# Second layer's segment maxima in a graph network: one pair of scans with a carry step at equal keys, and the keys turned ahead of the edge loop

## The chip, the cores and the metric

One of the eight cores of a Trainium2 chip runs the whole program. The metric is device time in microseconds, from the start to the end of one execution. Five engines work beside each other: TensorE (products and turnings of 128 x 128 tiles), VectorE, ScalarE, GpSimd (here it issues the indirect gathers) and SyncE (here it issues plain transfers).

## What is computed

Four layers of a graph network over 2048 nodes with 64 features and 65,536 edges that are sorted by target node. The change is in the second layer, an attention layer with 8 heads of 8 features:

```
m = leaky_relu(xl[src] + xr[dst] + e, 0.2)
logits = einsum('ehc,hc->eh', m, att[0])
mx = segment_max(logits, dst, num_segments=N)
ex = exp(logits - mx[dst])
denom = segment_sum(ex, dst, num_segments=N)
alpha = ex / (denom[dst] + 1e-16)
agg = segment_sum(alpha[:, :, None] * xl[src], dst, num_segments=N)
```

The change touches the line with `segment_max` and the exponent behind it: each edge needs, for each head, the largest logit among the edges with the same target.

## The kernel before

The program runs its layers one after the other: set-up of index tables, layer 0 (counts of edges in a dense matrix), layer 1 (called the second layer here, `l1` in the names), layers 2 and 3. No planner orders the instructions: each engine has its own written list, and semaphores join them. `done(eng, name, m)` waits until `m + 1` increments of a semaphore are there; `link` makes VectorE wait for its own last instruction; `steps` runs a body four times written out and then in a loop.

**The edge loop of the second layer** (the functions `step1`) takes 136 steps of 4 x 128 edges. In a step GpSimd issues gathers of the source nodes' rows (two or three; 374 in all) into one of four places; TensorE first turns the edge attributes (`turn_attrs`, L770), multiplies them (L777), and adds the target rows and those source rows that aren't gathered, by products with one-hot marks (L568, L582, L596). VectorE makes marks (L1427, L1437) and the logits (L1501, L1510, L1514, L1491); ScalarE makes other marks (`marks_T`, L1071 and L1075), copies the turned attributes (`attrs`, L1058) and the near source rows (`near1`, L983). SyncE then spills the step's source rows to memory (`keep`, L416). GpSimd may issue the gather of step q only when step q - 4 was spilled (L508). So the order on ScalarE at the loop's start is: attributes of step 0, marks of steps 0 and 1, then step by step.

**The maxima** (L1527 to L1592) follow the loop. The logits lie with 128 edges across the partitions. They are brought to a form in which each of the 128 partitions holds, for one head and one sixteenth of the edges, a row of TL = 4352 logits in the edges' order, beside the same row of keys (target numbers). VectorE writes keys (L1532) and logits (L1533) tile by tile; TensorE turns 34 tiles of each, four to a bank of its result memory and nine banks each (L813); ScalarE copies the banks out into `keyT` and `lgT` (L1096). VectorE then compares each key with its left neighbour (L1540) and makes a row `brk` that is 0 where they are equal and a very negative number where not (L1541). A scan "add `brk`, take the larger" to the right (L1545) and one to the left (L1549) give the maximum within each partition's row. The values at the ends of the 128 rows go to one partition by way of TensorE (`ends`, L821), small operations on one row find what each row must take over from its neighbours (L1558 to L1582), and TensorE spreads these carries back (L825, L1586). A second pair of scans, begun with the carries, gives the maxima of whole segments in every position. VectorE subtracts them in two halves (L1592), ScalarE takes the exponents (L1101), TensorE turns them back (L832), and ScalarE copies them to `lg` (L1106).

**The next loop** (`step1b`) adds up the weighted rows; it begins when all weights are in `lg` (`ex_out`).

## Time and profile before

| | us |
|---|---|
| median of 3 runs | 1772.85 |
| lowest and highest run | 1771.69, 1774.97 |
| profiled execution, its own time | 1773.18 |
| its span in the profile | 1771.4 |
| TensorE busy | 1451.2 (82%) |
| VectorE busy | 1309.5 (74%) |
| GpSimd busy | 788.4 (45%) |
| ScalarE busy | 590.5 (33%) |

The profile is one execution. The shares are means over stages that have different limits, so they say little on a change in one stage; that stage has to be read by itself. TensorE's and GpSimd's times are partly modelled. The second layer's edge loop lies from some 383 to 884 us of the span, the maxima from 884 to 957, the next loop behind that.

### The profile page before, as it was taken

To read this page: it belongs to the slowest core of one execution; us is meant where nothing else is said; L and a number is where in the kernel's file an instruction comes from. 1 tells how busy PE (TensorE), PEld (TensorE's weight loads), DVE (VectorE), ACT (ScalarE), POOL (GpSimd) and SP (SyncE) were. 2 spreads that over 40 slices of the span, in tenths; PEclk is the share of its full clock that TensorE was granted. 3 is DMA by queue.
4 is the path that set the end of the run, shared out by engine and by line. 5 is a ranking of instruction groups with operands and counts; after the bars stand their busy time and mean duration, and the time that the engine had idled before them with its cause. 6 is when DMAs were issued, how large, how long until landed. Compare 5 with 4: busy or idle time off the path is not lost.

```text
span 1771.4 us, 66175 instructions
## 1 busy us (share of the span) xinstructions
PE 1451.2 (82%) x22752; PEld 1173.8 (66%) x22754; DVE 1309.5 (74%) x3021; ACT 590.5 (33%) x1432; POOL 788.4 (45%) x797
## 2 busy tenths in 40 slices
PE   4766679948888888888725995799999999999786
PEld 2544432337777766667624995699999999999732
DVE  8566665268888888888888999777777777777702
ACT  1355530034444444444422221222322322322200
POOL 1000000027777777777600000477777777777200
PEclk8555569969999999999966998799999999999988
DMA  1000006225555545455401442344444444333130
GB/s 35 5 0 0 0 25 267 97 58 121 118 119 117 116 117 116 119 119 120 109 12 56 139 139 68 87 127 126 128 126 124 128 126 126 95 91 91 51 119 12
DMA packets 221525, 166.03 MB, mean 94 GB/s; under 512 B 121925, under 2 KB 207442, under 8 KB 220213
## 3 DMA queue, kind: packets, MB, share of 16 engines
q1 hardware_dynamic: 156293, 79.70, 16.1%
q10 hardware_dynamic: 40176, 46.88, 10.1%
q0 software_dynamic: 25024, 39.04, 9.0%
q8 instruction: 19, 0.31, 0.1%
q14 instruction: 13, 0.11, 0.0%
HBM read 127.11 MB, written 37.44 MB: 93 GB/s over the span
## 4 chain that ended last, share of the span: by engine, by line
PE 59%; DVE 14%; DMA 11%; issue 8%; POOL 3%; ACT 2%; SPq 2%; DVEq 0%; ACTq 0%; POOLq 0%
PE ps L582 16%; PE ps L912 9%; PE ps L568 6%; PE ps L847 6%; DMA adj<-xl_table,idx 5%; DMA xl_rows<-adj 4%; PE ps L953 3%; PE ps L877 3%; PE ps L705 3%; PE ps L721 3%; DVE low L1363 3%; POOL adj L511 3%; PE ps L731 2%; PE ps L777 2%; ACT adj L1012 2%
## 5 line engine op out<-in xcount | busy, mean ns | idle before, releaser
L511 POOL DMA_INDIRECT adj<-xl_table,idx x374 | 381.2, 1019 | 491.0 <-DMA idx<-srcI 379.1
L511 POOL DMA_INDIRECT adj<-a_table,idx x408 | 402.8, 987 | 375.2 <-DMA a_table<-adj 246.0
L582 PEld LDWEIGHTS ps<-low,adj 128*128 128x128 bf16 x13152 | 450.4, 98 | 67.6 <-issue 38.8
L582 PE MATMUL ps<-low,adj 128*128 128x64 bf16 x13152 | 483.7, 194 | 1.9 <-DVE adj L1427 0.5
L1427 DVE TENSOR_TENSOR adj<-low,adj 128x512 bf16<-128x512 f16 x1104 | 427.3, 418 | 3.4 <-DMA low<-step_ids 3.3
L568 PE MATMUL ps<-low 128*128 x3288 | 417.4, 207 | 7.5 <-DVEq L1641 7.5
L568 PEld LDWEIGHTS ps<-low 128*128 128x128 bf16 x3288 | 291.4, 99 | 12.5 <-issue 7.6
L912 PE MATMUL ps<-low 128*128 128x128 f32 x1088 | 245.8, 308 | 0.0
L1648 DVE TENSOR_TENSOR low<-ps,adj 128x384 f32<-128x384 f32 x136 | 75.8, 558 | 149.3 <-PE ps L877 149.3
L912 PEld LDWEIGHTS ps<-low 128*128 128x128 f32 x1088 | 164.0, 191 | 4.6 <-issue 0.2
L705 PE MATMUL ps<-low 128*128 128x128 bf16 x768 | 109.0, 295 | 65.8 <-issue 61.7
L1363 DVE TENSOR_TENSOR low<-low 128x2048 bf16<-128x2048 f16 x96 | 112.6, 1225 | 61.8 <-PE ps L705 61.6
L1444 DVE TENSOR_TENSOR low<-col_f,dstL 128x256 f32<-128x256 f32 (+1 forms) x340 | 150.0, 475 | 7.3 <-ACT adj L1106 7.0
L1134 ACT ACTIVATE low<-low 128x384 f32<-128x384 f32 x136 | 71.4, 525 | 227.4 <-DVE low L1648 227.4
L705 PEld LDWEIGHTS ps<-low 128*128 128x128 bf16 x768 | 87.1, 114 | 88.4 <-issue 83.8
L1012 ACT ACTIVATE adj<-ps (+1 forms) x97 | 99.5, 1025 | 80.2 <-PE ps L705 63.3
L983 ACT ACTIVATE adj<-ps 128x64 f32<-128x64 f32 (+1 forms) x136 | 32.2, 237 | 241.7 <-PE ps L582 110.2
L770 PE MATMUL ps<-ident,adj 128*64 128x128 f32 x138 | 38.3, 277 | 86.9 <-issue 58.8
L1075 ACT ACTIVATE low<-adj,ones 128x512 bf16<-128x512 bf16 x138 | 99.6, 722 | 10.7
L1501 DVE TENSOR_TENSOR low<-ps,adj 128x256 f32<-128x256 f32 x136 | 57.5, 423 | 61.5 <-DMA adj<-xl_table,idx 45.0
L1071 ACT ACTIVATE adj<-low,minus_p 128x512 bf16<-128x512 bf16 x138 | 98.9, 717 | 0.1
L777 PE MATMUL ps<-web,low 64*128 64x256 f32 x274 | 96.6, 433 | 0.2 <-issue 0.2
(320 smaller groups left out, 1843.7 us busy)
## 6 DMA issues: line engine op xcount, KB each, us to landing
low<-step_ids ACTq DMA_DIRECT2D x244, 160.0 KB
xl_rows<-adj SPq DMA_DIRECT2D x136, 128.0 KB
adj<-xl_rows SPq DMA_DIRECT2D x136, 128.0 KB, 2.1
adjacency<-adj SPq DMA_DIRECT2D x8, 2048.0 KB, 9.0
adj<-adjacency SPq DMA_DIRECT2D x96, 128.0 KB
low<-step_ids ACTq DMA_DIRECT2D x35, 192.0 KB
adj<-a_table,idx POOLq DMA_INDIRECT x408
adj<-xl_table,idx POOLq DMA_INDIRECT x374
```

Of the source, the lines that this page charges most:

```text
L511: pool.indirect_dma_start(dst(r, j), None, table[:, :], bass.IndirectOffsetOnAxis(idx[u][:, r * G + j:r * G + j + 1], 0)) \
L568: return pe.matmul(ga[s % SLOTS][:, j * width:(j + 1) * width], ohT[s % SLOTS][:, j * P:(j + 1) * P], table[:, part, :][:, bass.ds(places[ ...
L582: last = pe.matmul(kv[s % SLOTS][:, C:2 * C], ohS[s % SLOTS][:, b, :], table(part, b), start=b == 0 and part == 0, stop=b == NB - 1 and pa ...
L705: last = pe.matmul(flat[:, bass.ds(slots[u * STA + r], P)], ohA[u][:, 2 * e, :, j], ohA[u][:, 2 * e + 1, :, j], start=False, stop=True, sk ...
L777: pe.matmul(ga[s % SLOTS][:, 0:G * C], atT[s % SLOTS][:, :], web[:, :, :].rearrange("p j c -> p (j c)"), start=True, stop=False, skip_grou ...
L847: last = pe.matmul(acc[0:SUMW, bass.ds(here[j // DUO], P)], pay1b[s][:, j, 0:SUMW], oh1b[s][:, j, :], start=False, stop=True, skip_group_c ...
L912: last = pe.matmul(acc[:, bass.ds(known[s][j // DUO], P)], pay[s % SLOTS][:, j, :], oh[s % SLOTS][:, j, :], start=False, stop=True, skip_g ...
L1012: act.activation(rows_of[:, :, 0:PW * W8].rearrange("p i (w n) -> p w i n", n=W8), flat[:, bass.ds(src, PW * P)].rearrange("p (w i n) -> p ...
L1075: act.activation(ohT[s % SLOTS], apart, ACT.Relu, bias=ones[:, 0:1], scale=-1.0) \
L1363: v.tensor_tensor(ohA[u], ids[:, :, None, :].to_broadcast([P, 4, P, GA]), kcolA[:, None, :, :].to_broadcast([P, 4, P, GA]), ALU.is_equal) \
L1427: v.tensor_tensor(ohS[s % SLOTS][:, part, :], ids[:, None, :].to_broadcast([P, NB // CUTS, P]), node16[:, part, :], ALU.is_equal).then_inc ...
L1444: last = v.tensor_tensor(bufs[s % len(bufs)][:, a:a + n, :], col_f[:, None, 0:P].to_broadcast([P, n, P]), dstL[:, bass.ds(q * G + a, n)][: ...
```

## The change

Four things are done.

- The keys are copied, turned and put into `keyT` ahead of the edge loop, by way of the buffer `run` and four banks in rotation. On ScalarE the nine bank copies come behind the marks of steps 0 and 1, and the first copy of turned attributes behind them.
- Behind the loop the logits are added in two halves, and TensorE begins to turn them after the first. The comparison of keys waits for nothing any more.
- The second scan (to the left) reads what the first one made, so that one pair gives each position the maximum of its segment within the row. In place of the second pair of scans, two masks are made from the keys, 0 where a key equals the row's first (or last) key and very negative elsewhere, and a combined operation adds the carry to the mask and takes the larger of that and the maximum there.
- Carries, subtraction, exponents and turning back go in three parts (12, 12 and 10 tiles).

The diff, cut to what is spoken of:

```diff
@@ constants
-EXT = KG // 2
+HALF_KG = KG // 2
+PART = 12
+NPART = -(-KG // PART)
@@ TensorE, ahead of the edge loop
+            def turn_bank(bank, at_, by_tile, k):
+
+                for j in range(min(4, KG - k)):
+                    last = pe.transpose(ps[:, at_, j * P:(j + 1) * P], by_tile[:, (k + j) * P:(k + j + 1) * P], ident[:, :])
+                last.then_inc(S("bank_in"), 1)
+            wait_next("l1_keys")
+            for bank, k in enumerate(range(0, KG, 4)):
+                done(pe, "bank_out", bank - 4)
+                turn_bank(bank, 4 + bank % 4, run, k)
+            done(pe, "bank_out", NKB - 1)
@@ TensorE, behind the edge loop
-            bank = 0
-            for by_tile, made in ((brk, "l1_keys"), (run, "l1_logits")):
-                wait_next(made)
-                for k in range(0, KG, 4):
-                    done(pe, "bank_out", bank - 8)
-                    for j in range(min(4, KG - k)):
-                        last = pe.transpose(ps[:, bank % 8, j * P:(j + 1) * P], by_tile[:, (k + j) * P:(k + j + 1) * P],
-                                            ident[:, :])
-                    last.then_inc(S("bank_in"), 1)
-                    bank += 1
+            for n, k in enumerate(range(0, KG, 4)):
+                pe.wait_ge(S("l1_logits"), 1 if k + 4 <= HALF_KG else 2)
+                if n == 8:
+                    done(pe, "bank_out", NKB)
+                turn_bank(NKB + n, n % 8, run, k)
...
-                done(pe, "ex_made", min(k + 3, KG - 1) // EXT)
+                done(pe, "ex_made", k // PART)
@@ ScalarE, ahead of the edge loop
-            attrs(0, 0)
             for q in range(2):
                 marks_T(q, q, 0)
+            act.wait_ge(S("xl_out"), 16)
+            for bank, k in enumerate(range(0, KG, 4)):
+                done(act, "bank_in", bank)
+                w = min(4, KG - k)
+                act.activation(keyT[:, k * P:(k + w) * P], ps[:, 4 + bank % 4, 0:w * P], ACT.Copy).then_inc(S("bank_out"), 1)
+            attrs(0, 0)
             steps(act, step1)
@@ ScalarE, behind the edge loop
-            for k in range(0, KG, EXT):
+            for n, k in enumerate(range(0, KG, 4)):
+                done(act, "bank_in", NKB + n)
...
+            def exponent(m):
+                part = slice(m * PART * P, min((m + 1) * PART, KG) * P)
                 wait_next("shift_made")
...
+                act.activation(lgT[:, part], lgT[:, part], ACT.Exp).then_inc(S("ex_made"), 1)
...
+            def keep_weights(m):
+                for n in range(m * PART // 4, min((m + 1) * PART // 4, NKB)):
+                    done(act, "ex_in", n)
...
+            exponent(0)
+            for m in range(1, NPART):
+                exponent(m)
+                keep_weights(m - 1)
+            keep_weights(NPART - 1)
@@ VectorE, ahead of the edge loop
+            v.tensor_copy(by_tile(run[:, :]), by_group(dstK[:, 0:NQ * G])).then_inc(S("l1_keys"), 1)
@@ VectorE, behind the edge loop
-            v.tensor_copy(by_tile(brk[:, 0:TL]), by_group(dstK[:, 0:NQ * G])).then_inc(S("l1_keys"), 1)
-            v.tensor_tensor(by_tile(run[:, :]), lg[:, :].rearrange("p (g k h) -> p g k h", g=NG, h=H1),
-                            by_group(pen[:, 0:NQ * G]), ALU.add).then_inc(S("l1_logits"), 1)
+            for a, b in ((0, HALF_KG), (HALF_KG, KG)):
+                v.tensor_tensor(by_tile(run[:, :])[:, :, a:b, :],
+                                lg[:, :].rearrange("p (g k h) -> p g k h", g=NG, h=H1)[:, :, a:b, :],
+                                by_group(pen[:, 0:NQ * G])[:, :, a:b, :], ALU.add).then_inc(S("l1_logits"), 1)
...
-            scan_right(lgT[:, :], -BIG)
+            ahead = low[:, 0:TL]
+            link(v.tensor_tensor_scan(out=ahead, data0=brk[:, 0:TL], data1=lgT[:, :], initial=-BIG, op0=ALU.add, op1=ALU.max))
+            link(v.tensor_tensor_scan(out=run[:, ::-1], data0=brk[:, 1:TL + 1][:, ::-1], data1=ahead[:, ::-1],
+                                      initial=-BIG, op0=ALU.add, op1=ALU.max))
             v.tensor_copy(ends[:, 0:1], run[:, TL - 1:TL])
+            v.tensor_copy(ends[:, 1:2], run[:, 0:1])
             v.tensor_copy(ends[:, 2:3], keyT[:, 0:1])
             link(v.tensor_copy(ends[:, 3:4], keyT[:, TL - 1:TL]))
-            scan_left(lgT[:, :], -BIG)
-            v.tensor_copy(ends[:, 1:2], run[:, 0:1]).then_inc(S("ends_made"), 1)
+            v.sem_inc(S("ends_made"), 1)
+            apart = (ahead, brk[:, 0:TL])
+            for e in range(2):
+                v.tensor_scalar(apart[e], keyT[:, :], ends[:, 2 + e:3 + e], -BIG, ALU.not_equal, ALU.mult)
...
-            scan_right(lgT[:, :], carry[:, 0:1], out=keyT)
-            scan_left(keyT[:, :], carry[:, 1:2])
-            for k in range(0, KG, EXT):
-                part = slice(k * P, (k + EXT) * P)
+            for m in range(NPART):
+                part = slice(m * PART * P, min((m + 1) * PART, KG) * P)
+                for e in range(2):
+                    link(v.scalar_tensor_tensor(out=run[:, part], in0=apart[e][:, part], scalar=carry[:, e:e + 1],
+                                                in1=run[:, part], op0=ALU.add, op1=ALU.max))
                 v.tensor_tensor(lgT[:, part], lgT[:, part], run[:, part], ALU.subtract).then_inc(S("shift_made"), 1)
```

The first place is ScalarE's list at the start of the edge loop, from the last of four loads of ids to the first copy of near rows: L1058 copies turned attributes, L1071 and L1075 make marks, L983 copies near rows. Before:

```order
L976 DMA low<-step_ids 128x768
L1058 ACTIVATE low<-ps 64x128 [waits l1_tr]
L1071 ACTIVATE adj<-low,minus_p 128x512 [waits l1_ids0]
L1075 ACTIVATE low<-adj,ones 128x512 [waits l1_apart]
L1071 ACTIVATE adj<-low,minus_p 128x512 [waits l1_ohT,l1_ids1]
L1075 ACTIVATE low<-adj,ones 128x512 [waits l1_apart]
L1058 ACTIVATE low<-ps 64x128 [waits l1_tr]
L976 DMA low<-step_ids 128x640 [waits l1_ohS,l1_ohT]
L983 ACTIVATE adj<-ps 128x64 [waits l1_near_ps]
```

With the change (L1079 and L1083 are the marks, L1099 the bank copies, L1066 the attributes, L991 the near rows):

```order
L984 DMA low<-step_ids 128x768
L1079 ACTIVATE adj<-low,minus_p 128x512 [waits l1_ids0]
L1083 ACTIVATE low<-adj,ones 128x512 [waits l1_apart]
L1079 ACTIVATE adj<-low,minus_p 128x512 [waits l1_ohT,l1_ids1]
L1083 ACTIVATE low<-adj,ones 128x512 [waits l1_apart]
L1099 ACTIVATE adj<-ps 128x512 [waits bank_in,xl_out]
L1099 ACTIVATE adj<-ps 128x512 [waits bank_in] x7
L1099 ACTIVATE adj<-ps 128x256 [waits bank_in]
L1066 ACTIVATE low<-ps 64x128 [waits l1_tr] x2
L984 DMA low<-step_ids 128x640 [waits l1_ohS,l1_ohT]
L991 ACTIVATE adj<-ps 128x64 [waits l1_near_ps]
```

Nine copies stand between the marks and the first attributes, which stood ahead of the marks.

The second place is VectorE's list from the carries (a copy out of TensorE's result memory) to the start of the next loop. A scan is printed as SCALAR_TENSOR_TENSOR of 4352 columns. Before:

```order
L1586 COPY carry<-ps 128x1 [waits carry_ps]
L1586 COPY carry<-ps 128x1
L1545 SCALAR_TENSOR_TENSOR adj<-adj,carry 128x4352 [waits vector_chain]
L1549 SCALAR_TENSOR_TENSOR adj<-adj,carry 128x4352 [waits vector_chain]
L1592 TENSOR_TENSOR adj<-adj 128x2176 [waits vector_chain]
L1592 TENSOR_TENSOR adj<-adj 128x2176
L1596 MEMSET adj 128x4 x2
L1444 TENSOR_TENSOR low<-col_f,dstL 128x512 [waits ex_out]
```

With the change (L1609 are the combined operations, L1611 the subtractions):

```order
L1604 COPY carry<-ps 128x1
L1609 SCALAR_TENSOR_TENSOR adj<-low,carry,adj 128x1536 [waits vector_chain]
L1609 SCALAR_TENSOR_TENSOR adj<-adj,carry 128x1536 [waits vector_chain]
L1611 TENSOR_TENSOR adj<-adj 128x1536 [waits vector_chain]
L1609 SCALAR_TENSOR_TENSOR adj<-low,carry,adj 128x1536
L1609 SCALAR_TENSOR_TENSOR adj<-adj,carry 128x1536 [waits vector_chain]
L1611 TENSOR_TENSOR adj<-adj 128x1536 [waits vector_chain]
L1609 SCALAR_TENSOR_TENSOR adj<-low,carry,adj 128x1280
L1609 SCALAR_TENSOR_TENSOR adj<-adj,carry 128x1280 [waits vector_chain]
L1611 TENSOR_TENSOR adj<-adj 128x1280 [waits vector_chain]
L1615 MEMSET adj 128x4 x2
L1461 TENSOR_TENSOR low<-col_f,dstL 128x512 [waits ex_out]
```

Two scans over whole rows and two subtractions of halves became six combined operations and three subtractions of parts.

## Rows read from the trace of the kernel before

**Rows 1.** The page, costliest groups: GpSimd's gathers of the second layer.

```profile
L511 POOL DMA_INDIRECT adj<-xl_table,idx x374 | 381.2, 1019 | 491.0 <-DMA idx<-srcI 379.1
```

**Rows 2.** Timeline of GpSimd: its first and its twelfth gather of the loop.

```profile
382.74 1.11 POOL L511 DMA_INDIRECT adj<-xl_table,idx  x1 [377.25 <-DMA idx<-srcI]
...
397.14 1.02 POOL L511 DMA_INDIRECT adj<-xl_table,idx  x1 [0.30 <-issue]
```

**Rows 3.** Stretches: the maxima, and part of the next loop; first line the columns.

```profile
core 0: us, PE busy (x) PEld busy (x) DVE busy (x) ACT busy (x) POOL busy (x), PEclk, DMA share, GB/s
...
884.00:962.00 78.00, 22.38 (x131) 20.09 (x132) 65.18 (x46) 19.48 (x35) 0.00 (x0) 0.61 0.05 17
962.00:1100.00 138.00, 126.20 (x1093) 118.41 (x1091) 133.74 (x277) 33.58 (x137) 0.00 (x0) 0.97 0.42 124
```

**Rows 4.** Timeline of the maxima: start, duration, engine, line, idle before.

```profile
883.76 2.43 DVE L1532 COPY adj<-dstK 128x4352 f32<-128x4352 f32 x1
...
886.33 9.28 PE L813 MATMUL ps<-ident,adj 128*128 128x128 f32 x68 [4.17 <-DVE adj L1532]
...
892.75 4.69 DVE L1540 TENSOR_TENSOR adj<-adj 128x4351 f32<-128x4351 f32 x1 [1.96 <-issue]
...
897.47 2.43 DVE L1541 TENSOR_SCALAR adj<-adj 128x4351 f32<-128x4351 f32 x1
899.93 9.23 DVE L1545 TENSOR_TENSOR_SCAN adj<-adj 128x4352 f32<-128x4352 f32 x1
...
918.97 1.87 PE L821 MATMUL ps<-ident,ends 128*1 128x128 f32 x8 [23.35 <-DVE ends L1556]
920.87 0.87 DVE L1561 COPY xT<-ps 1x128 f32<-1x128 f32 x4 [1.96 <-PE ps L821]
...
927.03 9.29 DVE L1545 TENSOR_TENSOR_SCAN adj<-adj,carry 128x4352 f32<-128x4352 f32 x1
...
945.67 4.76 DVE L1592 TENSOR_TENSOR adj<-adj 128x2176 f32<-128x2176 f32 x2
...
950.47 2.02 ACT L1101 ACTIVATE adj<-adj 128x2176 f32<-128x2176 f32 x1 [0.32 <-DVE adj L1592]
...
955.60 1.85 ACT L1106 ACTIVATE adj<-ps 128x512 f32<-128x512 f32 x4 [0.24 <-PE ps L832]
```

**Rows 5.** VectorE's groups by shape: a combined operation, and a column scalar.

```profile
L1622 DVE SCALAR_TENSOR_TENSOR h<-h,x 128x1024 f32<-128x1024 f32 x1 | 1.2, 1226 | 0.0
...
L1251 DVE TENSOR_SCALAR adj<-adj 128x280 f32<-128x280 f32 x2 | 0.6, 364 | 0.0
```

**Rows 6.** Timeline of the start of the edge loop.

```profile
373.06 0.69 DVE L1482 TENSOR_TENSOR adj<-ps,low 128x512 f32<-128x512 f32 x1 [4.00 <-ACT low L1045]
...
383.57 2.77 DVE L1427 TENSOR_TENSOR adj<-low,adj 128x512 bf16<-128x512 f16 x8 [3.27 <-DMA low<-step_ids]
...
385.66 0.39 PE L770 MATMUL ps<-ident,adj 128*64 128x128 f32 x1 [10.93 <-DMA adj<-in_edge_attr_dram]
...
386.26 0.71 ACT L1071 ACTIVATE adj<-low,minus_p 128x512 bf16<-128x512 bf16 x1
...
386.94 1.19 PE L777 MATMUL ps<-web,low 64*128 64x256 f32 x2 [0.23 <-issue]
...
388.57 0.72 ACT L1075 ACTIVATE low<-adj,ones 128x512 bf16<-128x512 bf16 x1
...
391.48 0.22 ACT L983 ACTIVATE adj<-ps 128x64 f32<-128x64 f32 x1 [2.03 <-PE ps L582]
...
391.79 0.37 SPq L323 DMA_DIRECT2D xl_rows<-adj  x1
...
391.83 0.87 PE L777 MATMUL ps<-web,low 64*128 64x256 f32 x2
...
394.60 0.22 ACT L983 ACTIVATE adj<-ps 128x64 f32<-128x64 f32 x1 [1.31 <-PE ps L582]
```

**Rows 7.** Chain of waits in the edge loop: longest and shortest spill.

```profile
433.85 3.67 DMA xl_rows<-adj
...
678.96 1.69 DMA xl_rows<-adj
```

More of the change, by code:

```diff
@@ L805, in _ @@
             done(pe, "l1_near", NQ - 1)
-            bank = 0
-            for by_tile, made in ((brk, "l1_keys"), (run, "l1_logits")):
-                wait_next(made)
-                for k in range(0, KG, 4):
-                    done(pe, "bank_out", bank - 8)
-                    for j in range(min(4, KG - k)):
-                        last = pe.transpose(ps[:, bank % 8, j * P:(j + 1) * P], by_tile[:, (k + j) * P:(k + j + 1) * P],
-                                            ident[:, :])
-                    last.then_inc(S("bank_in"), 1)
-                    bank += 1
+            for n, k in enumerate(range(0, KG, 4)):
[3 more added lines that the diff above has]
+                turn_bank(NKB + n, n % 8, run, k)
             wait_next("ends_made")
-            done(pe, "bank_out", bank - 1)
+            done(pe, "bank_out", 2 * NKB - 1)
             for k in range(4):
@@ L1090, in _ @@
                 act.wait_ge(S(f"l1_ids{s}"), 16 * NQ // GS + 16)
-            bank = 0
-            for dst in (keyT, lgT):
-                for k in range(0, KG, 4):
-                    done(act, "bank_in", bank)
-                    n = min(4, KG - k)
-                    act.activation(dst[:, k * P:(k + n) * P], ps[:, bank % 8, 0:n * P], ACT.Copy) \
-                        .then_inc(S("bank_out"), 1)
-                    bank += 1
-            for k in range(0, KG, EXT):
-                wait_next("shift_made")
-                act.activation(lgT[:, k * P:(k + EXT) * P], lgT[:, k * P:(k + EXT) * P], ACT.Exp) \
-                    .then_inc(S("ex_made"), 1)
-            for n, k in enumerate(range(0, KG, 4)):
-                done(act, "ex_in", n)
-                w = min(4, KG - k)
-                act.activation(lg[:, :].rearrange("p (g k h) -> p k g h", g=NG, h=H1)[:, k:k + w, :, :],
-                               ps[:, n % 8, 0:w * P].rearrange("p (k g h) -> p k g h", k=w, h=H1), ACT.Copy) \
-                    .then_inc(S("ex_out"), 1)
+            for n, k in enumerate(range(0, KG, 4)):
+                done(act, "bank_in", NKB + n)
+                w = min(4, KG - k)
+                act.activation(lgT[:, k * P:(k + w) * P], ps[:, n % 8, 0:w * P], ACT.Copy).then_inc(S("bank_out"), 1)
+            def exponent(m):
+                part = slice(m * PART * P, min((m + 1) * PART, KG) * P)
+                wait_next("shift_made")
+                act.activation(lgT[:, part], lgT[:, part], ACT.Exp).then_inc(S("ex_made"), 1)
+            def keep_weights(m):
+                for n in range(m * PART // 4, min((m + 1) * PART // 4, NKB)):
+                    done(act, "ex_in", n)
+                    k, w = 4 * n, min(4, KG - 4 * n)
+                    act.activation(lg[:, :].rearrange("p (g k h) -> p k g h", g=NG, h=H1)[:, k:k + w, :, :],
+                                   ps[:, n % 8, 0:w * P].rearrange("p (k g h) -> p k g h", k=w, h=H1), ACT.Copy) \
+                        .then_inc(S("ex_out"), 1)
+            exponent(0)
[3 more added lines that the diff above has]
+            keep_weights(NPART - 1)
             def weights1b(q, s, i):
@@ L1476, in _, with by_group, by_tile @@
                                         scalar=float(P), in1=part_f[:, :, None].to_broadcast([P, NB, P]), op0=ALU.mult, op1=ALU.add))
+            def by_group(t):
+                return t.rearrange("p (g k) -> p g k", g=NG)[:, :, :, None].to_broadcast([P, NG, KG, H1])
+            def by_tile(t):
+                return t.rearrange("p (k g h) -> p g k h", g=NG, h=H1)
+            v.tensor_copy(by_tile(run[:, :]), by_group(dstK[:, 0:NQ * G])).then_inc(S("l1_keys"), 1)
             for k in range(4):
```

10 lines of the change are left out of this document (removed).

## The prediction

> **What bounds the kernel now.** I read the costliest groups first, then the stage of the change by stretches, then two timelines: the start of the second layer's edge loop and the stretch behind it. The reader is to see in the first view that GpSimd issues 374 gathers for that loop, 1.019 us each, and that of its 491.0 us of idle time 379.1 come before the first one [rows 1]. The remaining 111.9 us are 374 pauses of 0.30, so from 382.74 on it issues without a longer pause [rows 1, 2]: the loop runs at GpSimd's pace. In the stretches, GpSimd is at rest from 884 to 962 us, VectorE is busy 65.18 of 78 us there at a granted TensorE clock of 0.61, and the loop behind it has VectorE busy 133.74 of 138 us [rows 3]. So a microsecond of VectorE's chain between 884 and 957 that goes is a microsecond of the end, and the loop behind only moves. In the loop itself a delay costs what GpSimd is made to wait and nothing else.
>
> **The stretch behind the loop, part by part.** All from one timeline [rows 4].
>
> *Keys and addition.* Before: 883.76 (copy of the keys) to 899.93 (first scan), 16.17 us; in them the copy of 2.43 and an idle 1.96 in which the key banks are still on their way. After: two halves of the addition, 2176 columns each; the pair of subtractions at 945.67 has that shape and took 4.76. Then comparison and scaling as before, 892.75 to 899.93, 7.18. Sum 11.94, **4.2 us less**. The logits are turned beside it: 34 tiles at the pace of the 68 at 886.33 (9.28 / 68 = 0.137 us) are 4.7 us from the first half on, and VectorE needs them some 9.5 us after it. If TensorE took twice as long, 9.3, the cover would be just used up and nothing yet lost.
>
> *First two scans.* Two full scans remain (9.23 each); the second reads the first's result, which costs no more. The four small copies stand behind them instead of around them. **0**; bounds 0.3 either way.
>
> *Masks.* Before, VectorE waits from 918.97 to 920.87 for TensorE to turn the ends, 1.90 us. After, it makes two masks of 4352 columns in that time. The nearest row is the scaling of 4351 columns at 897.47, 2.43; a scalar read from a column is new at this size. The form with one took 0.364 us at 280 columns [rows 5]: the 0.16 us fixed and 0.06 for the column, both found below, and 280 columns at the scaling's 0.54 ns give 0.37, at the comparison's 1.04 ns 0.51, so it keeps the fast rate; a scan with the carry column costs 0.06 more than one without (9.29 against 9.23). 2 x 2.49 = 5.0, less 0.1 of overlap, less the 1.90 wait: **3.0 us more**. Lowest bound 2.8 (2.43 each, no column price); highest 7.5 (each at the comparison's 4.69).
>
> *Work on one row.* 920.87 to 927.03, 6.16, unchanged.
>
> *Carries and subtraction.* Before: 927.03 to 945.67 + 4.76 = 950.43, 23.40 us: two more scans, two subtractions. After: three parts of 1536, 1536 and 1280 columns, two combined operations (add the carry, take the larger) and a subtraction each. Two-source rows give the price: 1.226 us for 1024 columns [rows 5], 4.69 for 4351, so 1.04 ns per column and 0.16 per instruction; 1536 columns 1.76, 1280 columns 1.49, with the carry column 0.06 more. 2 x 1.82 + 1.76 = 5.40, twice, and 2 x 1.55 + 1.49 = 4.59: 15.4. **8.0 us less.** Lower bound of the new price: the same rows. Upper: the scan's 9.29 for 4352, which would make the six combined operations 18.6 instead of 9.9; the 1024-column row is itself such a combined operation, so I take its price.
>
> That small instructions pay a fixed price speaks against cutting the tail in three; the 0.16 above holds it. The Trainium skill, page "VectorE: DVE Perf Modes", section on the TRN2 errata, puts the fixed part of a VectorE instruction from SBUF at 58 cycles of 0.96 GHz in its table, 0.06 us. By that figure (an estimate from the page) the nine parts and two masks would be 1.1 us shorter and the time 1762.1; the rows' 0.16 stands.
>
> *Exponents and turning back.* Before: 950.43 to 955.60 + 1.85 = 957.45, 7.02 us, since half of the exponents (2.02) and most of the nine copies came last. After, behind the last subtraction: the exponents of 1280 columns, 1.2 to 1.3; then ScalarE has the second part's three copies and the third's three left, at 0.48 each (four took 1.85), 2.8; 0.2 for handing over. 4.3, **2.7 us less**. TensorE's ten last tiles, 1.4 us at 0.137 and 2.7 at half that pace, lie beside the second part's copies and the first of the third's.
>
> Sum of the stretch: -4.2 + 3.0 - 8.0 - 2.7 = **-11.9 us**.
>
> **The start of the loop.** The keys are now turned here. VectorE's copy (2.43) fits in the 4.00 us it waited before 373.06 [rows 6]; nothing is behind it in that time. If that cover were gone, it would be at most 2.43 on the tables. TensorE is idle for 10.93 us before its first attribute turn at 385.66, and turns the first four banks in it. ScalarE is the difficulty: its two pairs of marks come first, and they need the first ids, which VectorE's row shows there at 383.57. Marks took 386.26 to 389.29, 3.03 us, so they end at 386.6 and the nine bank copies start. At ScalarE's 0.48 they end at 390.9; if TensorE sets the pace of the 18 tiles left, at twice 0.137 each, at 392.6. TensorE waits for the last one before its first attribute turn; from there to the first product of the loop it was 1.28 (385.66 to 386.94), and from that to ScalarE's copy of the near rows 4.54 the first time and 2.77 the second (391.83 to 394.60). So that copy, at 391.48 before, comes at 395.0 to 398.4. I take 396.2, 4.7 later: TensorE has then turned tiles for 5 us, so the second step's pace is the nearer one.
>
> Behind it wait, in order, the first spill (SP, 391.79 before) and GpSimd's twelfth gather (397.14), which needs that spill landed. ScalarE's later marks and id loads move too, but their waits are on this same step. Spills took 1.69 to 3.67 us to land in the chain [rows 7], so the first one was there at 393.5 to 395.5, against 396.84 when GpSimd could use it: 1.4 to 3.4 us to spare, middle 2.4. The stall is 4.7 - 2.4 = **2.3 us more**; bounds 0.1 (3.5 late, 3.4 to spare) and 5.5 (6.9 late, 1.4 to spare). The fifteenth gather and later ones have the stall itself as new room, so one stall is all, and GpSimd, which has no idle time to give, doesn't win it back.
>
> Total -11.9 + 2.3 = -9.6. The sum stands against the profiled execution, 1773.18; the median shown is 1772.85, 0.33 below, and 9.6 less than it is 1763.25, rounded **1763.2 us**.
>
> **Rivals.**
> 1. *The start is hidden.* Marks or banks are quicker, or spills land early, and GpSimd doesn't wait: 1761.0. For it: the room of 1.4 to 3.4 us. Against: ScalarE's order, which puts nine copies before the first attribute copy.
> 2. *The whole delay passes.* If TensorE and not GpSimd set the loop's pace, 4.7 would reach the end: 1765.7. For it: the chain of waits follows TensorE through the first steps. Against: 374 pauses of 0.30 and none longer [rows 1, 2].
> 3. *The masks run at one column per cycle*: 7.5 instead of 3.0, 1767.7. Against: the row at 897.47.
> 4. *Slower: the banks go one at a time.* Four tiles at half pace 1.1, copy 0.5, two hand-overs of 0.3 (the pause before each gather [rows 2]): 2.2 per bank, nine are 19.8 instead of 5.1. GpSimd then stands 2.3 + 14.7 = 17.0 us, more than the 11.9 saved: 1777.9. It decides from a stall of 15.4 us on. For it: each bank does wait for a copy. Against: it is the copy four banks back, and half of the banks are turned before ScalarE starts.
> 5. *The comparison doesn't run beside the turning*, since something else holds the new first scan until the logits are copied: up to the 4.7 us of turning come back on the path, 1767.9. Against: the cover worked out above, 4.7 us needed of 9.5.
>
> **How the numbers follow.** Forecast 0.62, rival 1 0.13, rival 2 0.12, rival 3 0.06, rival 4 0.03, rival 5 0.04. The range takes in the stall's bounds (1761.1 to 1766.5), a little under rival 1 for the small terms, and reaches to rivals 3 and 5: 1760.0 to 1768.0. Masks at the high price and a full stall together (1770) and rival 4 stay out. 0.2% of this kernel, 3.5 us, is about what a measurement can tell from no change. All cases but rival 4 and the far ends of 3 and 5 are below 1769.3: faster 0.94, same 0.03, slower 0.03.
>
> **What would show it.** In the changed profile: the first scan about 12 us behind the last logits reduction; masks near 2.5 us each, and VectorE not waiting for the turned ends; combined operations of 1.8 and 1.55; the weights done some 4.3 us behind the last subtraction; at the start a single pause of GpSimd of about 2 us before its twelfth gather, the near copy at about 396 and the last gather about 2 us later than before. The prediction is wrong if GpSimd pauses again in later rounds, if the masks take over 4 us, or if VectorE idles before the first scan.

## The result and the profile after

The changed kernel takes 1764.78 us (median of 12 runs, 1761.3 to 1770.3), the kernel before, on the same chip, 1774.88 us (12 runs, 1770.77 to 1777.22). The ratio is 0.9955, with a 95% interval of 0.9944 to 0.9966: some 8 us less, 0.45%; the two medians by themselves lie 10.1 apart. The profiled execution took 1764.96 us with a span of 1763.2, 8.2 less than the span before. Cut at three instants that both kernels have, it splits like this (us):

| part | before | after | difference |
|---|---|---|---|
| start to first gather of the loop | 382.74 | 381.20 | -1.5 |
| first gather to first copy or addition behind the loop | 501.02 | 504.78 | +3.8 |
| from there to the next loop's first operation | 73.73 | 61.31 | -12.4 |
| from there to the end | 813.9 | 815.9 | +2.0 |

The last part runs the same work in both kernels; the first holds VectorE's copy of the keys and the turning of four banks now, both in idle time. Over all profiles of this study, with the keys moved or not, the two came out between 380.0 and 383.0, and between 813.5 and 820.0, so their differences here are within what single executions differ by. The two in the middle are the change.

**The stretch of the maxima.** The timeline of VectorE, with TensorE's turning of the ends and ScalarE's last copies among it (start, duration, engine, line, idle time before), answers to [rows 4]:

```profile
885.98 4.76 DVE L1552 TENSOR_TENSOR adj<-adj,pen 128x2176 f32<-128x2176 f32 x2
890.67 4.68 DVE L1560 TENSOR_TENSOR adj<-adj 128x4351 f32<-128x4351 f32 x1
...
897.85 9.22 DVE L1564 TENSOR_TENSOR_SCAN low<-adj 128x4352 f32<-128x4352 f32 x1
907.11 9.22 DVE L1565 TENSOR_TENSOR_SCAN adj<-adj,low 128x4352 f32<-128x4352 f32 x1
...
916.82 1.86 PE L829 MATMUL ps<-ident,ends 128*1 128x128 f32 x8 [22.70 <-DVEq L1571]
916.85 2.49 DVE L1574 TENSOR_SCALAR low<-adj,ends 128x4352 f32<-128x4352 f32 x1
919.25 2.48 DVE L1574 TENSOR_SCALAR adj<-adj,ends 128x4352 f32<-128x4352 f32 x1
921.65 0.87 DVE L1579 COPY xT<-ps 1x128 f32<-1x128 f32 x4
...
927.82 1.82 DVE L1609 SCALAR_TENSOR_TENSOR adj<-low,carry,adj 128x1536 f32<-128x1536 f32 x1
...
941.75 1.49 DVE L1611 TENSOR_TENSOR adj<-adj 128x1280 f32<-128x1280 f32 x1
...
944.45 2.80 ACT L1118 ACTIVATE adj<-ps 128x512 f32<-128x512 f32 x6
947.29 0.69 DVE L1461 TENSOR_TENSOR low<-col_f,dstL 128x512 f32<-128x512 f32 x1 [4.02 <-ACT adj L1118]
```

VectorE has no idle time from the additions to the ends. The two masks stand beside TensorE's 1.86 us, where it idled 1.96 before, and last 3 us longer than that wait did. Two scans and two subtractions have become nine operations of 1.5 to 1.8 us.

**The start of the loop.** GpSimd's timeline, where before every pause was 0.30 [rows 2]; lines with a pause of 0.30 are left out behind the first:

```profile
381.20 1.11 POOL L513 DMA_INDIRECT adj<-xl_table,idx  x1 [375.71 <-DMA idx<-srcI]
...
396.74 0.94 POOL L513 DMA_INDIRECT adj<-xl_table,idx  x1 [1.87 <-DMA xl_rows<-adj]
...
401.14 1.10 POOL L513 DMA_INDIRECT adj<-xl_table,idx  x1 [0.70 <-issue]
...
427.49 1.22 POOL L513 DMA_INDIRECT adj<-xl_table,idx  x1 [1.58 <-DMA xl_rows<-adj]
```

There are three pauses, not one: before the 12th, the 15th and the 34th gather. Above the usual 0.30 each they are 1.57, 0.40 and 1.28, 3.25 in sum, and the last gather is issued 497.11 us after the first, 3.15 later than before (493.96). These gathers need the first, second and ninth spill (for the second pause the profile names no releaser). SyncE's issues of those three, and of the ninth in the kernel before:

```profile
393.94 0.37 SPq L325 DMA_DIRECT2D xl_rows<-adj  x1
...
397.20 0.36 SPq L325 DMA_DIRECT2D xl_rows<-adj  x1
...
423.15 0.39 SPq L325 DMA_DIRECT2D xl_rows<-adj  x1
```

```profile
419.09 1.15 SPq L323 DMA_DIRECT2D xl_rows<-adj  x1
```

From the issue of the spill to the gather it was 2.80, 3.94 and 4.34 us. Counted from the first gather, the first spill is issued 3.7 us later than before and the ninth 5.6 later (41.95 against 36.35).

ScalarE and TensorE at the start of the loop (answering to [rows 6]):

```profile
384.92 3.23 ACT L1099 ACTIVATE adj<-ps 128x512 f32<-128x512 f32 x6
...
393.62 0.22 ACT L991 ACTIVATE adj<-ps 128x64 f32<-128x64 f32 x1 [2.43 <-PE ps L584]
```

```profile
385.55 4.10 PE L797 MATMUL ps<-ident,adj 128*128 128x128 f32 x18 [10.53 <-ACT adj L1099]
...
391.04 0.69 PE L779 MATMUL ps<-web,low 64*128 64x256 f32 x2
```

The copy of the first near rows follows the end of the loop's first step on TensorE. It comes 12.42 us behind the first gather, where it came 8.74 behind it before: 3.7 later.

### The profile page after: what moved, and what is told of

Same layout as the page of the kernel before. It is cut to its first block, busy times and chain, and to the rows that moved or that the text cites. A ratio compares the mean times of both kernels' runs of the same rounds, so it can differ in the third digit from the quotient of the medians.

```text
span 1763.2 us, 66185 instructions
## 1 busy us (share of the span) xinstructions
PE 1456.9 (83%) x22752; PEld 1179.1 (67%) x22754; DVE 1304.3 (74%) x3029; ACT 591.4 (34%) x1433; POOL 785.6 (45%) x797
## 4 chain that ended last, share of the span: by engine, by line
PE 70%; DVE 14%; issue 7%; DMA 4%; ACT 3%; SPq 1%; POOL 1%; DVEq 0%; ACTq 0%; POOLq 0%
PE ps L584 21%; PE ps L920 9%; PE ps L570 7%; PE ps L855 6%; PE ps L779 4%; PE ps L961 3%; PE ps L885 3%; PE ps L723 3%; PE ps L707 3%; DVE low L1380 3%; PE ps L598 2%; DMA adj<-xl_table,idx 2%; PE ps L733 2%; ACT adj L1020 2%; DMA xl_rows<-adj 1%
## 5 line engine op out<-in xcount | busy, mean ns | idle before, releaser
L513 POOL DMA_INDIRECT adj<-xl_table,idx x374 | 381.3, 1020 | 492.6 <-DMA idx<-srcI 377.5
L570 PEld LDWEIGHTS ps<-low 128*128 128x128 bf16 x3288 | 291.7, 99 | 12.4 <-issue 7.6
L991 ACT ACTIVATE adj<-ps 128x64 f32<-128x64 f32 (+1 forms) x136 | 32.2, 237 | 242.9 <-PE ps L584 119.1
L1083 ACT ACTIVATE low<-adj,ones 128x512 bf16<-128x512 bf16 x138 | 99.6, 722 | 10.7
L1079 ACT ACTIVATE adj<-low,minus_p 128x512 bf16<-128x512 bf16 x138 | 98.9, 717 | 2.6 <-DMA low<-step_ids 2.5
```

The costliest lines, as they stand in the source:

```text
L513: pool.indirect_dma_start(dst(r, j), None, table[:, :], bass.IndirectOffsetOnAxis(idx[u][:, r * G + j:r * G + j + 1], 0)) \
L570: return pe.matmul(ga[s % SLOTS][:, j * width:(j + 1) * width], ohT[s % SLOTS][:, j * P:(j + 1) * P], table[:, part, :][:, bass.ds(places[ ...
L1083: act.activation(ohT[s % SLOTS], apart, ACT.Relu, bias=ones[:, 0:1], scale=-1.0) \
```

## The experiments

Ratios are to the kernel before on the same chip (its medians lay between 1772.83 and 1774.88), medians of 12 runs where no number stands beside them; the last two kernels were run once, beside one run of the kernel before (1770.67). All kernels were profiled once; "loop" is the time from the first gather to the first operation behind the loop, "stretch" from there to the next loop's first operation, "near" from the first gather to the first near copy; the pauses are GpSimd's, those over 0.36 us, 0.30 of each being usual ("net" is without it). Two runs of one kernel showed what a single profile of the loop can tell: 501.63 and 504.62 us without a pause in either, the 374 gathers lasting 382.1 and 384.5 us in sum. Pauses are therefore compared, and loops only beside the mean gather.

| kernel | median us | ratio to before, interval | loop | near | pauses over 0.36 | mean gather | stretch |
|---|---|---|---|---|---|---|---|
| before | 1774.88 | | 501.02 | 8.74 | none | 1.019 | 73.73 |
| changed | 1764.78 | 0.9955, 0.9944 to 0.9966 | 504.78 | 12.42 | 1.87, 0.70, 1.58 | 1.020 | 61.31 |
| tail alone | 1766.64 | 0.9966, 0.9952 to 0.998 | 498.76 | 9.23 | none | 1.013 | 65.76 |
| keys alone | 1773.3 | 1.0005, 0.9989 to 1.0022 | 502.42 | 12.43 | 1.81, 0.72, 1.12 | 1.015 | 69.21 |
| copies first | 1766.12 | 0.9956, 0.9944 to 0.9969 | 507.98 | 12.56 | 1.72, 0.57, 1.86 | 1.030 | 61.55 |
| lighter TensorE | 1767.94 | 0.9973, 0.9959 to 0.9987 | 504.83 | 12.42 | 1.82, 0.61 | 1.024 | 61.31 |
| one part | 1772.93 | 0.9989, 0.9974 to 1.0004 | 508.1 | 14.49 | 3.68, 1.32, 0.72, 0.77, 2.13 | 1.020 | 67.06 |
| five parts | 1767.8 | 0.997, 0.9956 to 0.9984 | 504.24 | 12.42 | 1.80, 1.14 | 1.023 | 61.11 |
| marks on VectorE | 1761.56 (6 runs) | 0.9937, 0.9919 to 0.9955 | 501.63 | 10.05 | none | 1.022 | 61.31 |
| the same again | 1764.3 (8 runs) | 0.9944, 0.9924 to 0.9965 | 504.62 | 10.06 | none | 1.028 | 61.53 |
| comparison early | 1766.76 | 0.9969, 0.9956 to 0.9982 | 508.15 | 10.09 | none, one gather of 7.00 | 1.038 | 58.42 |
| in eight pieces | 1765.63 (6 runs) | 0.9941, 0.9922 to 0.996 | 505.52 | 8.33 | none | 1.029 | 59.74 |
| comparison alone early | 1764.37 (1 run) | 0.9964 | 507.15 | 10.00 | none, one gather of 5.24 | 1.036 | 59.20 |
| scaling whole early | 1763.08 (1 run) | 0.9957 | 504.07 | 10.08 | none, one gather of 2.91 | 1.027 | 58.64 |

### Each half of the change alone

Tail alone: keys are copied and turned behind the loop again, all that follows stays as changed.

```diff
 TensorE, ahead of the loop
-            wait_next("l1_keys")
-            for bank, k in enumerate(range(0, KG, 4)):
-                done(pe, "bank_out", bank - 4)
-                turn_bank(bank, 4 + bank % 4, run, k)
 VectorE, behind the loop
+            v.tensor_copy(by_tile(brk[:, 0:TL]), by_group(dstK[:, 0:NQ * G])).then_inc(S("l1_keys"), 1)
```

> The changed kernel with the keys turned behind the edge loop again, as in the kernel before (copy, addition, turning and comparison in the old order); the pair of scans, the masks and the three parts stay. Two theories on the edge loop, whose length I take from the first gather to the addition behind it (before 501.0 us, changed 504.8): ROOM says that GpSimd paces it and a late start costs only what exceeds some 2.4 us of room; WHOLE says that TensorE paces it as much and the start's whole delay (the first near copy 3.7 us later, counted from the first gather) reaches the end. Both expect here the loop at 501.0 +- 1, since the start is the old one, and the stretch of the maxima at 65.5 us (changed 61.3, plus 4.2 for copy and wait): 0.4 us above the changed kernel, 8.2 below the kernel before.

Keys alone: the keys turned ahead of the loop and the addition in halves, but two pairs of scans, two halves of subtraction and exponents as before.

```diff
-            for m in range(NPART):
-                part = slice(m * PART * P, min((m + 1) * PART, KG) * P)
...
+            scan_right(lgT[:, :], carry[:, 0:1], out=keyT)
+            scan_left(keyT[:, :], carry[:, 1:2])
+            for k in range(0, KG, EXT):
+                part = slice(k * P, (k + EXT) * P)
```

> The kernel before with the move of the keys alone (keys turned ahead of the loop, addition in two halves), old scans and old tail. Stretch of the maxima 73.7 - 4.2 = 69.5 us, loop 504.8 +- 1 under both ROOM and WHOLE: 0.4 us below the kernel before, so the move by itself is worth nothing that a measurement can tell. If the loop comes out at 501, the longer loop of the changed kernel is chance and not the start.

The stretches are as expected, 65.76 and 69.21: 8.0 of the 12.4 us come from the tail, 4.5 from the keys. But the keys alone leave the time as it was, 1.0005, since the same three pauses come with them (net 2.75 us); the tail alone has no pause and about 0.34%. What the move of the keys takes from the stretch it mostly gives back at the start of the loop; the changed kernel's interval overlaps that of the tail alone too, so no time shows that the move of the keys gains anything.

### Where the late start comes from, and who sets the pace

Two theories stand in the expectations: ROOM, that GpSimd sets the loop's pace and a late start costs only what exceeds some 2.4 us of room, and WHOLE, that TensorE sets it as much, so that all of a delay passes to the end.

Copies first: the nine bank copies ahead of ScalarE's first marks instead of behind them.

```diff
-            for q in range(2):
-                marks_T(q, q, 0)
             act.wait_ge(S("xl_out"), 16)
...
+            for q in range(2):
+                marks_T(q, q, 0)
             attrs(0, 0)
```

> The changed kernel with ScalarE's nine key copies ahead of its first two pairs of marks, so that they fill its wait for the ids. Near copy of step 0 at 9.7 us behind the first gather (before 8.7, changed 12.4). ROOM: no pause of GpSimd over 0.4 us, loop 501.0, time 3.8 us below the changed kernel. WHOLE: loop 502.0, time 2.8 below.

A miss. TensorE had its first product sooner (7.99 us behind the first gather instead of 9.84), and yet the near copy came at 12.56. The stretches of this kernel (first line the columns; the second stretch is the loop's first step on TensorE) show at what clock that step ran:

```profile
core 0: us, PE busy (x) PEld busy (x) DVE busy (x) ACT busy (x) POOL busy (x), PEclk, DMA share, GB/s
384.55:388.64 4.09, 1.07 (x5) 0.32 (x3) 0.00 (x0) 3.86 (x8) 3.04 (x4) 0.50 0.27 39
388.64:393.20 4.56, 4.54 (x62) 3.72 (x62) 0.00 (x0) 0.11 (x1) 3.57 (x4) 0.50 0.28 68
```

and the same two of the changed kernel:

```profile
385.55:391.04 5.49, 4.71 (x21) 3.96 (x21) 0.00 (x0) 4.29 (x10) 4.27 (x5) 0.52 0.24 39
391.04:393.60 2.56, 2.55 (x62) 2.10 (x62) 0.00 (x0) 0.16 (x1) 1.95 (x3) 1.00 0.51 93
```

The 62 matmuls of the step ran at a granted clock of 0.50 (1.2 GHz) for 4.56 us there, and at 1.00 for 2.56 us here. That the step ran fast in the changed kernel is not owed to the turning of the keys ahead of it. Stretches on both sides of the rise, in the changed kernel and then in the kernel before:

```profile
389.80:390.70 0.90, 0.42 (x2) 0.26 (x2) 0.00 (x0) 0.34 (x2) 0.59 (x2) 0.50 0.08 18
390.90:391.80 0.90, 0.76 (x7) 0.43 (x8) 0.00 (x0) 0.30 (x2) 0.59 (x2) 1.00 0.00 0
```

```profile
391.20:392.10 0.90, 0.83 (x7) 0.48 (x5) 0.31 (x1) 0.62 (x2) 0.60 (x2) 0.50 0.18 61
392.30:393.20 0.90, 0.90 (x22) 0.57 (x20) 0.90 (x4) 0.81 (x3) 0.59 (x2) 1.00 0.51 159
```

The rise lies 9.5 to 9.7 us behind the first gather in the changed kernel and 9.4 to 9.6 behind it in the kernel before, where no keys are turned there; the tail alone, without them too, has it at 9.4 to 9.6. The step of the changed kernel began at 9.84, just behind it, because it was late; that of the kernel before began at 4.20 and ran at 0.50. With the copies first TensorE had rested 2.39 us for ScalarE's marks ahead of the step, and the clock still stood at 0.50 when the step ended, 12.55 us behind the first gather. Whether the rest put the rise off is not shown.

Lighter TensorE: leaves out the third part of the table, 16 of the 48 products of near rows of every fourth step, so that its sums lack that part. It asks whether TensorE's lateness reaches the end of the loop.

```diff
-                    for part in range(3):
+                    for part in range(2):
```

> The changed kernel without the lowest third of the products for the second near row in every fourth step: 16 of 48 products left out, so the smallest part of those rows is missing in the result. 48 took 1.40 us, so a round of four steps has 0.47 us less of TensorE's work, 34 rounds 15.9. ROOM (GpSimd paces): loop within 2 us of 504.8. WHOLE (TensorE paces): loop up to 16 us shorter, at least 6.

The loop did not change: 504.83, with the gathers 1.9 us longer in sum (383.2 against 381.3) and 1.42 us less of pauses, where TensorE's pace would have made it 6 to 16 us shorter. So GpSimd sets the pace. The first two pauses stand, the third is gone. That alone does not tell what made the third: with five parts (below), whose loop is the changed kernel's, it is missing too, where the second pause was 0.44 longer and gather 34, at 45.65, came 3.97 us behind its spill's issue. The spill tells it. With fewer products the ninth was issued here:

```profile
420.68 0.87 SPq L325 DMA_DIRECT2D xl_rows<-adj  x1
```

That is 39.43 us behind the first gather instead of 41.95, and gather 34, at 45.25, had not to wait for it. In the changed kernel the near copy of the ninth step comes at 40.42, 35.52 before: TensorE was still late there, and its lateness is in the third pause.

One part: carries, subtraction and exponents in one piece of 34 tiles, which should cost nothing at the start.

```diff
-PART = 12
+PART = 36
```

> The changed kernel with carries, subtraction, exponents and turning back in one part of 34 tiles instead of three. Carries and subtraction 2 x 4.75 + 4.69 = 14.2 us (changed 15.4), but behind them all exponents (3.8) and 34 tiles with nine copies (6.5 to 7) instead of 4.05: stretch of the maxima 66.8 us against 61.3, time 5.5 us above the changed kernel. If the three parts bought nothing, it would be 1.2 below.

The stretch came out at 67.06 as expected, 5.75 more than in three parts. The start came out otherwise: in this execution TensorE's first step ran at 0.50, the near copy came at 14.49, and GpSimd paused five times, 7.1 us net of 0.30 each. The second step ran at 0.50 too (4.49 us), so that its near copy came 7.5 us later than before (19.40 against 11.86). Beside the changed kernel's 3.7 us late and 3.25 lost this is a second dose, 7.5 late and 7.1 lost. (At 12.4 to 12.6 the other kernels lost 1.8 to 3.25 net.)

Marks on VectorE: copies first, and the first two pairs of target marks made by VectorE, which idles there, so that ScalarE has nothing but the copies ahead of the first attributes.

```diff
-            for q in range(2):
-                marks_T(q, q, 0)
 VectorE
             for q in range(2):
+                v.wait_ge(S(f"l1_ids{q}"), 16)
+                v.tensor_scalar(ohT[q], idb[q][:, P:P + EC], part_f[:, 0:1], None, ALU.is_equal).then_inc(S("l1_ohT"), 1)
```

> The changed kernel with the first two steps' target marks made by VectorE, which waits there, instead of ScalarE; the key copies then come first and TensorE goes from turning keys to the loop without a rest. Near copy of step 0 at 8.2 to 9 us behind the first gather (before 8.7, changed 12.4, copies first 12.6, where TensorE rested and went at half pace). ROOM: GpSimd makes no pause over 0.4 us, 3.2 us below the changed kernel at equal gather durations. If pauses stay, the delay of the start is not what makes them.

> The kernel with the first two target marks on VectorE once more, on the same chip as the pieces, to have it in more runs: 1761.6 us, with 1760 to 1764 as its bounds, no pause of GpSimd over 0.4 us, the loop 501 to 504 us. ROOM: faster than the changed kernel by 2 to 4 us. WHOLE (what TensorE is late passes to the end): the same as the changed kernel less the 2.4 us by which its first step is earlier.

The near copy came at 10.05 and 10.06, later than expected, and 1.3 us later than before: TensorE did not rest here, but its step began 5.75 us behind the first gather, ahead of the rise of the clock, and ran at 0.50 for most of its length. GpSimd did not pause at all in either profile: 1.3 us late costs nothing. In time this version stands at 0.9937 and 0.9944, below the changed kernel's 0.9955, but the intervals overlap: by the pauses it is 3 us better, by the times that is likely and not shown.

### The size of the parts

```diff
-PART = 12
+PART = 8
```

> The changed kernel with parts of 8, 8, 8, 8 and 2 tiles. Carries and subtraction 16.6 us (15.4 with three parts: six more instructions at 0.16 to 0.22 of fixed price), the rest behind the last subtraction 2.1 instead of 4.05: stretch 60.6 against 61.3, 0.7 us below the changed kernel. If the fixed price were the 0.06 us of the page on VectorE, 1.6 below.

The stretch was 61.11. Subtractions of 1024 and 256 columns took these times (VectorE's timeline):

```profile
941.01 1.23 DVE L1611 TENSOR_TENSOR adj<-adj 128x1024 f32<-128x1024 f32 x1
...
943.19 0.42 DVE L1611 TENSOR_TENSOR adj<-adj 128x256 f32<-128x256 f32 x1
```

768 columns make 0.81, so 1.05 ns a column and 0.15 us for the instruction, and the part of 256 columns costs half as much again as its columns alone. Five parts gain 0.2 us over three, where 0.7 was expected. The Trainium skill, page "VectorE: DVE Perf Modes", section on the TRN2 errata, which the prediction cited for 58 cycles, also states a measured fixed part of about 150 cycles there; at 0.96 GHz that is 0.16 us (an estimate from the page). The trace agrees with this one, by its 0.15.

### The comparison, earlier still

Marks on VectorE and the comparison of keys ahead of the loop, in VectorE's 6 us of idle time.

```diff
             v.sem_inc(S("l1_apart"), 2)
+            done(v, "low_made", 3)
+            done(v, "bank_out", NKB - 1)
+            v.memset(brk[:, 0:1], 0.0)
+            v.memset(brk[:, TL:TL + 1], 0.0)
+            link(v.tensor_tensor(brk[:, 1:TL], keyT[:, 1:TL], keyT[:, 0:TL - 1], ALU.is_equal))
+            link(v.tensor_scalar(brk[:, 1:TL], brk[:, 1:TL], -1.0, BIG, ALU.add, ALU.mult))
```

> The kernel of the run before (marks on VectorE), and the comparison of keys with its scaling ahead of the loop too, in VectorE's wait for the first near copy. Stretch of the maxima 61.3 - 7.1 = 54.2 us; VectorE is some 2 us late with its first sum, which GpSimd needs only at the twelfth gather. ROOM: no pause over 0.4 us, time 10.3 below the changed kernel. If VectorE's lateness does cost, a pause at the twelfth gather shows it, and the gain is 7 to 9.

Two misses. The stretch fell by 2.9 only, to 58.42: the first scan now waits for the turned logits (VectorE's timeline):

```profile
889.52 4.76 DVE L1559 TENSOR_TENSOR adj<-adj,pen 128x2176 f32<-128x2176 f32 x2
898.50 9.22 DVE L1566 TENSOR_TENSOR_SCAN low<-adj 128x4352 f32<-128x4352 f32 x1 [4.21 <-ACT adj L1105]
```

They are there 8.98 us after the additions begin. And the loop lost more than that. GpSimd's fifth and sixth gather, and VectorE beside them:

```profile
386.64 7.00 POOL L513 DMA_INDIRECT adj<-xl_table,idx  x1 [0.30 <-issue]
393.95 1.19 POOL L513 DMA_INDIRECT adj<-xl_table,idx  x1 [0.30 <-issue]
```

```profile
386.38 4.69 DVE L1552 TENSOR_TENSOR adj<-adj 128x4351 f32<-128x4351 f32 x1
...
391.10 2.43 DVE L1553 TENSOR_SCALAR adj<-adj 128x4351 f32<-128x4351 f32 x1
```

The gather ends 0.11 us after VectorE's second instruction (it is the one that the next expectation calls the fourth). Whether VectorE held it (BLOCKED) or its late first step cost the time and the long gather only stands there (LATE START), three more kernels were to tell: the two operations cut into eight pieces (four ahead of the loop, one behind each of the first four steps); the comparison whole and early with the scaling behind the loop; and the comparison in eight pieces with the scaling whole, both early.

```diff
+            def compare(k):
+                a, b = max(k * TL // 8, 1), (k + 1) * TL // 8
+                link(v.tensor_tensor(brk[:, a:b], keyT[:, a:b], keyT[:, a - 1:b - 1], ALU.is_equal))
+                link(v.tensor_scalar(brk[:, a:b], brk[:, a:b], -1.0, BIG, ALU.add, ALU.mult))
```

> The kernel with the first two target marks on VectorE, and the comparison of the keys ahead of the edge loop as before, but cut into eight pieces of 544 columns: four in VectorE's idle time ahead of the first step (an addition of about 0.7 us and a multiplication of about 0.4 us each, some 4.7 us together), and one at the end of each of the first four steps. LATE START (VectorE's later first addition is what cost the 6 us, and the long gather is only where the profiler puts it): the pieces end later than the whole comparison did, 4 of them ahead of the loop and the others in it, so pauses of GpSimd of 2 us or more in the first twenty gathers and a loop of 507 us or more. The stretch of the maxima is as in the run with the whole comparison early, 58.4 us, since the first scan waits there for the turned logits.

> The kernel with the first two target marks on VectorE, and of the early comparison only the comparison of two sources, whole (4351 columns, 4.69 us, from about 386.4), while the scaling of 2.43 us stays behind the loop. It tells which of the two long instructions held the gather of 7.00 us. BOTH HOLD: the gather issued inside the comparison ends about when the comparison does, so it lasts up to 4.7 us + what it has left then, 4 to 5.5 us, and the loop is 3 to 5 us longer than the 501.6 and 504.6 measured without it. ONLY THE SCALING HOLDS: no gather lasts over 1.5 us here, the loop is as without it.

> The same, but the comparison cut into eight pieces (0.73 us each, about 386.4 to 392.5) and the scaling whole behind them (2.43 us, to about 395), both ahead of the loop. BOTH HOLD: gathers that are issued inside a piece are up to 0.7 us longer, and the one that meets the scaling lasts up to 3.4 us. ONLY THE COMPARISON HOLDS: the first as above, and none over 1.7 us beside the scaling. In both cases the first addition of the loop is about 3.3 us later (395 instead of 391.6), which makes the first spill later too, so that GpSimd may pause once for 1 to 3 us.

With pieces no gather up to 402 us lasted over 1.46 us, and GpSimd did not pause: BLOCKED, though the stretch, 59.74, missed the expected 58.4. The time is 0.9941, against 0.9944 for the kernel without an early comparison on the same chip, so what the stretch gains does not show in it. With the comparison whole and alone (a single run, 1764.37 beside 1770.67 before), the gather that met it, on GpSimd's timeline:

```profile
386.22 5.24 POOL L513 DMA_INDIRECT adj<-xl_table,idx  x1 [0.31 <-issue]
```

The comparison ran from 385.94 to 390.63. With the scaling whole, from 393.97 to 396.40 (a single run, 1763.08 beside the same 1770.67):

```profile
394.30 2.91 POOL L513 DMA_INDIRECT adj<-xl_table,idx  x1 [0.30 <-issue]
```

So both hold it: a gather issued 0.3 us into either ended 0.8 us behind it. The Trainium skill, page "SBUF — State Buffer", section on who interferes with whom, says that VectorE and GpSimd share one pair of ports, which the one that issues first keeps for its whole instruction, while the other waits, where VectorE's instruction runs in a two-port fast mode. The scaling, which goes at half of the comparison's time per column (2.43 against 4.69), agrees with it by its 2.91 us. Of an instruction with two sources in SBUF the same page of the Trainium skill says that it contends with a GpSimd instruction that reads SBUF and not with one that only writes it, and infers that it leaves the making of DMA descriptors alone. The 5.24 us show that a gather as a whole is held.

## Why the prediction held, and which step failed

The time, 1764.8, is 1.6 us above the forecast and inside the range; the gain, 8.0 us by the ratio and 10.1 by the medians, has the sign and the size of the forecast's 9.6. But GpSimd did pause again in later rounds, which the prediction had named as a sign of being wrong: in that step it was. By its steps:

- **Keys, addition, first scan: held.** 11.87 us from the additions to the scan, forecast 11.94. The turning stood beside the comparison; where the comparison was made early, the logits were there 8.98 us behind the additions, 2.9 us ahead of the time at which this scan starts, and the forecast had thought 4.8.
- **Masks: held.** 2.49 and 2.48. The work on the row starts 4.83 us behind the start of the turning of the ends, 1.90 before: 2.9 more, forecast 3.0.
- **Carries and subtraction: held.** 927.82 to 943.24 is 15.42, forecast 15.4; the rows are 1.82, 1.76, 1.55 and 1.49, all as forecast.
- **Exponents and turning back: held.** 943.24 to 947.29 is 4.05, forecast 4.3.
- The stretch in sum: -12.4, forecast -11.9.
- **The start of the loop: the place was right, and the size was wrong.** The near copy was 3.7 us late (forecast 4.7), the room 2.1 (2.4), so the first pause is 1.57 net (2.3), at the twelfth gather as forecast. The step that failed is "one stall is all": two more pauses followed, of 0.40 and 1.28, and the term is +3.25 instead of +2.3. The prediction took the first pause as room enough for every later gather. It was not, for two reasons. From a spill's issue to its gather it was 3.94 us the second time and 4.34 the ninth, where the first took 2.80 (that the second pause too is a wait for its spill is taken from this order, not shown). And TensorE's lateness did not shrink: the ninth spill was issued 5.6 us late, and with fewer products 3.1 late and without a pause. Why the lateness grew from 3.7 to 5.6 stays open.
- **The reason for the 4.7 was not the one that acted.** The prediction took the faster pace for the first step because TensorE has turned tiles ahead of it. The clock was at 0.50 while it turned them, and rose where it rises without them; the step was fast because it was late. With one part, the same order of work had a near copy 5.75 us late. That the near copy's 3.7 lies inside the stated bounds is in part luck.
- **Rivals.** The start was not hidden. On the whole delay passing, the lighter TensorE decided against it: the pace is GpSimd's. In sum, though, 3.25 of 3.7 us passed, which is that rival's price and not its mechanism. Masks at one column per cycle, banks one at a time and a comparison that stands alone did not come.

The forecast's own error of half a microsecond in the stretch and the one of a microsecond at the start cancel in part. Of the difference of 8.2 in the spans, -12.4 and +3.25 are explained, 0.5 of the loop lies in the gathers' own durations and behind the last one, and the rest lies in the parts ahead of the loop and behind the maxima.

## What to carry to other kernels

Work that is moved out of a bare stretch into the start of a pipelined loop is not free because an engine idles there: ask what the first transfer of the loop waits for, and how much later it may come, since what exceeds that room comes back, and some rounds later again, while the late engine has not caught up. Give such work to an engine that has nothing of the loop's first step behind it: two pairs of marks on an idle VectorE, with the copies first on ScalarE, took all pauses away. And where GpSimd issues gathers as here, cut long VectorE operations into pieces beside it.

## What the runs showed of the hardware that was not expected

- One VectorE instruction of 4351 columns, with two sources or with one, holds a gather for as long as it lasts: 5.24 and 2.91 us instead of 0.94, and 7.00 for two in a row. Pieces of 544 columns cost up to half a microsecond: gathers issued inside one lasted 1.23 and 1.46 where all was cut, and 1.21 to 1.29, four in a row, where the comparison alone was.
- The first step of a loop takes 2.56 us on TensorE at a granted clock of 1.00 and 4.56 at 0.50. In the changed kernel, the kernel before, the tail alone and the marks on VectorE the clock rose 9.4 to 9.7 us behind the first gather, with or without keys turned ahead of it; a step begun before that ran slow. With the copies first it rose some 3 us later, and in the kernel with one part, whose order of work is the changed kernel's, only after two steps at 0.50 (the third, from 20.0 us on, was at 1.00). In eight pieces it was up when the step began, 5.75 us behind the first gather, where the marks on VectorE, with the same work on TensorE, had it at 0.50. So a fast first step cannot be counted on, and what decides the time of the rise was not tried.
